# Two softmax attentions of a four-layer network: a subtraction on GpSimd for the stacked keys and queries of the first, masks of the maximum as TensorE products in the other

**Trace summary.** One profiled execution on the slowest core, in us unless ns is written; L12 is line 12 of the kernel. 1 busy time (PEld: TensorE's weight loads), 2 busy tenths in 40 slices (PEclk: granted clock), 3 DMA queues, 4 the chain that ended last, 5 costly groups with the idle time before them and its releaser, 6 DMA issues. The chain is left out here.

```text
span 2382.9 us, 38803 instructions
## 1 busy us (share of the span) xinstructions
PE 1838.4 (77%) x10676; PEld 1344.7 (56%) x10676; DVE 1639.2 (69%) x5275; ACT 1248.8 (52%) x2205; POOL 861.6 (36%) x1215
## 2 busy tenths in 40 slices
PE   5888888488466999969988898929954877659990
PEld 4666666355344777745555555518843766547770
DVE  5888888479775565467877787727755766546774
ACT  3665665266233445446655556508855222148883
POOL 3544445289214444310011111124651033331663
PEclk7999999699667999979999999959985999869995
DMA  4111110042004455510011111026632000033653
GB/s 140 28 27 26 26 26 23 14 188 110 36 27 108 146 186 169 169 27 19 23 28 32 28 30 32 23 89 197 239 112 81 5 27 27 26 108 108 215 190 109
DMA packets 94117, 192.08 MB, mean 81 GB/s; under 512 B 15372, under 2 KB 54223, under 8 KB 86816
## 3 DMA queue, kind: packets, MB, share of 16 engines
q1 hardware_dynamic: 75712, 142.38, 18.8%
q0 software_dynamic: 18272, 48.21, 6.2%
HBM read 105.04 MB, written 57.72 MB: 68 GB/s over the span
## 5 line engine op out<-in xcount | busy, mean ns | idle before, releaser
L1039 ACT ACTIVATE L_attn_probs<-L_attn_SE 128x384 f32<-128x384 f32 (+1 forms) x640 | 332.8, 537 | 332.4 <-PE L_attn_SE L849 190.7
L1148 DVE CUSTOM_DVE_ANT_0 L_attn_SM<-L_attn_SM,L_attn_max_mask 128x256 f32<-128x256 f32 (+3 forms) x1024 | 428.9, 465 | 86.3 <-PE L_attn_SM L832 70.8
L832 PE MATMUL L_attn_SM<-L_attn_k_head,L_attn_q_st 128*128 128x256 f32 (+2 forms) x1024 | 281.7, 351 | 76.0 <-DVE L_attn_mx L1148 64.7
L348 POOL TENSOR_TENSOR rstd<-ve,m_half 128x4 f32<-128x4 f32 x48 | 51.8, 1080 | 689.4 <-DVE ve L342 689.2
L839 PE MATMUL L_attn_SE<-L_attn_qm_st,L_attn_k_head 128*128 128x256 f32 (+2 forms) x1024 | 260.1, 323 | 15.9 <-DVE L_attn_qm_st L1170 14.1
L832 PEld LDWEIGHTS L_attn_SM<-L_attn_k_head,L_attn_q_st 128*128 128x128 f32 x1024 | 170.7, 195 | 170.9 <-DVE L_attn_mx L1148 137.6
L2706 POOL DMA_INDIRECT token_y<-L_ffn_ytok,L_ffn_home x184 | 195.1, 1060 | 192.6 <-DVE L_ffn_ytok L2917 145.5
L839 PEld LDWEIGHTS L_attn_SE<-L_attn_qm_st,L_attn_k_head 128*128 128x128 f32 x1024 | 168.3, 193 | 68.0 <-ACT L_attn_probs L1039 34.1
L2965 DVE TENSOR_TENSOR L_ffn_h_lo<-L_ffn_h,L_ffn_h_hi 128x512 fp32r<-128x512 f32 x216 | 150.5, 697 | 75.0 <-ACT L_ffn_h_hi L2801 71.0
L2800 ACT ACTIVATE L_ffn_h<-L_ffn_H,L_ffn_ew 128x512 f32<-128x512 f32 x216 | 149.7, 693 | 85.7 <-PE L_ffn_H L485 78.6
L769 POOL TENSOR_SCALAR_AFFINE_SELECT L_attn_probs<-L_attn_probs 128x256 f32<-128x256 f32 x256 | 105.9, 414 | 200.7 <-ACT L_attn_probs L1039 198.5
(11 more groups left out here) (430 smaller groups left out, 4716.9 us busy)
## 6 DMA issues: line engine op xcount, KB each, us to landing
L_ffn_ew<-split_w SPq DMA_DIRECT2D x47, 1026.5 KB, 5.3
split_w<-es_both POOLq DMA_DIRECT2D x34, 512.0 KB, 4.8
slot_x<-es_zero SPq DMA_DIRECT2D x8, 2080.0 KB, 10.2
L_attn_k_head<-L_attn_k_st SPq DMA_DIRECT2D x256, 64.0 KB, 2.0
L_ffn_wt<-L_ffn_weight_rows SPq DMA_DIRECT2D x8, 2048.0 KB, 7.1
x_tok<-x_new SPq DMA_DIRECT2D x48, 256.0 KB, 2.3
L_ffn_xs<-slot_x SPq DMA_DIRECT2D x46, 260.0 KB
es_raw<-in_L_ffn_w POOLq DMA_DIRECT2D x34, 256.0 KB, 4.5
```

What stands on the lines that cost most here:

```text
L832: mm = pe.matmul(SM[s % 2][:, col:col + nb * P], q_st[g % 2][:, a * P:(a + 1) * P], k_head[g][:, r, b0 * P:(b0 + nb) * P], start=k == 0, s ...
L1039: act.activation(probs[(g * N + s) % NP][:, lo:hi], SE[s % NSE][:, lo:hi], ACT.Exp).then_inc(exp_done, 1)
L1148: last = dve.tensor_tensor_reduce(SM[s % 2][:, used:used + nu * P], SM[s % 2][:, used:used + nu * P], max_mask[:, first:first + nu, :].rea ...
```

**Old kernel.**

- time, median of 3 (lowest to highest): 2383.54 us (2379.26 to 2388.31)
- the profiled execution's own time, its span: 2384.65 us, 2382.9 us
- busy: TensorE products, weight loads: 1838.4 us (77%), 1344.7 us (56%)
- busy: VectorE, ScalarE, GpSimd: 1639.2 (69%), 1248.8 (52%), 861.6 us (36%)
- the maximum of a slot's scores, line 1148, VectorE, x1024: 428.9 us, mean 465 ns; accumulator read 144.2 us, mean 141 ns
- score products for the maxima, line 832, TensorE, x1024: 281.7 us, mean 351 ns
- 128x512 f32 TENSOR_TENSOR of GpSimd, line 2277, x64: 104.1 us, mean 1657 ns
- GpSimd's seven weight transfers, line 756: issued from 26.99 to about 31 us
- first product of line 832: 31.7 us

**Computes.**

```python
def _L0_attn_ref(x, Wq, Wk, Wv, Wo):
    rel = jnp.arange(S)[:, None] - jnp.arange(S)[None, :]
    mask = jnp.where((rel >= 0) & (rel < 128), 0.0, -1e30)
    q, k, v = (proj(Wq), proj(Wk), proj(Wv))
    scores = jnp.einsum('bhqd,bhkd->bhqk', q, k) / sqrt(8) + mask
    attn = jax.nn.softmax(scores, axis=-1)
    y = jnp.einsum('bhqk,bhkd->bhqd', attn, v)
    return jnp.einsum('bsd,ed->bse', y.transpose(0, 2, 1, 3).reshape(B, S, D_MODEL), Wo)

def _L2_attn_ref(x, Wq, bq, Wk, bk, Wv, bv, Wo, bo, attn_scale):
    ...
    blk = idx // 64 * 64
    masked = (blk[:, None] >= blk[None, :]) & (idx[None, :] - idx[:, None] - 2 * (kb - qb) >= 1)
    scores = jnp.where(masked, -jnp.inf, jnp.einsum('bqhd,bkhd->bhqk', q, k) * attn_scale[0])
    attn = jax.nn.softmax(scores, axis=-1)
    ...
```

**Modification.** In the first attention the splits move from VectorE to GpSimd, and become one subtraction, `raw - raw_hi`; for this ScalarE writes `raw_hi` with a scale and bias that are nonzero only in the rows that are to be subtracted (`low_rows`). In GpSimd's queue the split of keys stands behind slot 1 and that of queries behind slot 3. In the third layer's attention the splits stay as they are; the mask of the maximum is now added by one bf16 product of 128x128 for each block of scores (`max_masks`, four for each head), and VectorE takes the maximum by a plain `tensor_reduce`.

```diff
--- before.py
+++ after.py
@@ -611,7 +611,7 @@
     N = SLOTS * GH
     NP = 8
     NSE = 3
-    MASKED = 2 if windowed else 4
+    MASKED = 2
 
 
     NV = N // GH
@@ -661,6 +661,7 @@
         w = Weights(nc, ctx, net, name, WIDTH)
         masks = sb("masks", [P, MASKS, P], BF16)
         q_bias = sb("q_bias", [P, GROUPS])
+        low_rows = [sb(f"low_rows{k}", [P, 1 + GROUPS]) for k in range(2)]
         v_t = sb("v_t", [P, CH])
         vals = sb("vals", [P, NB, HEADS, QUAD])
         v_last = sb("v_last", [P, NB, GH, DH])
@@ -670,7 +671,7 @@
         qm_st = [sb(f"qm_st{i}", [P, CH], F32R) for i in range(2)]
         k_st = [sb(f"k_st{i}", [P, CH], F32R) for i in range(2)]
         k_head = [sb(f"k_head{g}", [P, GH, CH], F32R) for g in range(GROUPS)]
-        max_mask = sb("max_mask", [P, MASKED, P])
+        max_mask = sb("max_mask", [P, MASKED, P]) if windowed else None
         mx = sb("mx", [P, HEADS, NB])
         m_rest = sb("m_rest", [P, NB, GH])
         m_stage = sb("m_stage", [P, NB, P], BF16)
@@ -776,9 +777,26 @@
                             keep_allowed(c, g, s)
                             if g == 2 and s == AT_START + 2 and lag is not None:
                                 norm.pool_root(pool, lag)
+                            if s == AT_K + 1 and (g < 2 or more):
+                                split(f"K{(g + 2) % GROUPS}", c, (c, g))
+                            if s == AT_Q + 1 and (g < 2 or more):
+                                split(f"Q{(g + 2) % GROUPS}", c)
+
+                def split(e, c, placed=None):
+
+                    g, k = int(e[1]), int(e[0] == "K")
+                    pool.wait_ge(free["A"], nth("A", e, c) + 1)
+                    if placed is not None:
+                        pool.wait_ge(k_placed[placed[1]], 16 * GH * (placed[0] + 1))
+                    dst = (k_st if k else q_st)[g % 2]
+                    pool.tensor_tensor(dst[:], raw[k][:], raw_hi[k][:].bitcast(F32), ALU.subtract).then_inc(split_ready, 1)
+
+                def split_before():
+                    for e in ("K0", "Q0", "K1", "Q1"):
+                        split(e, -1)
 
                 if gate is None:
-                    chunks(pool, lambda: None, windowed_body, lambda: norm.pool_root(pool, NC - 1), first=FIRST)
+                    chunks(pool, split_before, windowed_body, lambda: norm.pool_root(pool, NC - 1), first=FIRST)
                 else:
                     gate.pool_begin(pool)
                     norm.pool_root(pool, 0)
@@ -830,8 +848,10 @@
                     r, slot = s // SLOTS, max_slots[s % SLOTS]
                     for k, (a, b0, nb, col, u0, nu, mk) in enumerate(slot):
                         mm = pe.matmul(SM[s % 2][:, col:col + nb * P], q_st[g % 2][:, a * P:(a + 1) * P],
-                                       k_head[g][:, r, b0 * P:(b0 + nb) * P], start=k == 0, stop=k == len(slot) - 1)
-                    mm.then_inc(smax_full, 1)
+                                       k_head[g][:, r, b0 * P:(b0 + nb) * P], start=k == 0,
+                                       stop=windowed and k == len(slot) - 1)
+                    if windowed:
+                        mm.then_inc(smax_full, 1)
 
                 def exp_scores(g, s):
                     r, slot = s % GH, exp_slots[s // GH]
@@ -842,6 +862,14 @@
                     if windowed:
                         mm.then_inc(sexp_full, 1)
 
+                def max_masks(s):
+                    last = max_slots[s % SLOTS][-1]
+                    for slot in max_slots[s % SLOTS]:
+                        for k, (table, mcol) in enumerate(slot[6]):
+                            mm = pe.matmul(SM[s % 2][:, mcol:mcol + P], net.ident16[:], masks[:, table, :],
+                                           start=False, stop=slot is last and k == len(slot[6]) - 1)
+                    mm.then_inc(smax_full, 1)
+
                 def exp_masks(s):
                     last = exp_slots[s // GH][-1]
                     for slot in exp_slots[s // GH]:
@@ -853,6 +881,8 @@
                 def max_slot(c, g, s):
                     max_wait(c, g, s)
                     max_scores(g, s)
+                    if not windowed:
+                        max_masks(s)
 
                 def slots(c, g, s, c1, g1, ahead_slots):
 
@@ -1027,6 +1057,8 @@
                     bias = w.raw[:, BIAS + 4 + g:BIAS + 5 + g] if k else q_bias[:, g:g + 1]
                     scale = 1.0 if k else w.raw[:, BIAS + 10:BIAS + 11]
                     act.activation(raw[k][:], A[:], ACT.Identity, bias=bias, scale=scale)
+                    if windowed:
+                        bias, scale = low_rows[k][:, 1 + g:2 + g], low_rows[k][:, 0:1]
                     act.activation(raw_hi[k][:], A[:], ACT.Identity, bias=bias, scale=scale).then_inc(free["A"], 1)
 
                 def exps(c, g, s):
@@ -1100,7 +1132,7 @@
                 w.act_split(act)
                 if gate is not None:
                     gate.act_begin(act)
-                act.wait_ge(bias_ready, 1)
+                act.wait_ge(bias_ready, 2)
                 act.activation(net.spare[:, 0:1], w.raw[:, 0:1], ACT.Exp)
                 chunks(act, before, body, after, first=FIRST)
 
@@ -1140,11 +1172,15 @@
                     dve.wait_ge(smax_full, i * N + s + 1)
                     if s == 0:
                         wait(dve, m_staged, i)
-                    if not isinstance(i, int):
+                    if windowed and not isinstance(i, int):
                         settle(dve, net)
                     for a, b0, nb, col, u0, nu, mk in slot:
                         used = col + (u0 - b0) * P
-                        first = MASKED - nu if windowed else 0
+                        first = MASKED - nu
+                        if not windowed:
+                            last = dve.tensor_reduce(mx[:, GH * g + r, a:a + 1], SM[s % 2][:, used:used + nu * P],
+                                                     AX.X, ALU.max)
+                            continue
                         last = dve.tensor_tensor_reduce(SM[s % 2][:, used:used + nu * P], SM[s % 2][:, used:used + nu * P],
                                                         max_mask[:, first:first + nu, :].rearrange("p n k -> p (n k)"),
                                                         1.0, NEG * 2, ALU.add, ALU.max,
@@ -1197,14 +1233,16 @@
                     dve.tensor_tensor(a_lo[:], B[:], a_hi[:].bitcast(F32), ALU.subtract).then_inc(free["B"], 1)
 
                 def before():
-                    split("K0", -1)
-                    split("Q0", -1)
+                    if not windowed:
+                        split("K0", -1)
+                        split("Q0", -1)
                     for s in range(N):
                         maximum(0, 0, s)
-                        if s == 2:
+                        if s == 2 and not windowed:
                             split("K1", -1)
                         if s == 4:
                             values(-1)
+                        if s == 4 and not windowed:
                             split("Q1", -1)
                     stage_max(0, 0)
                     add_max("T0", -1)
@@ -1229,7 +1267,7 @@
                                 gate.dve_choose(dve, lag2)
                             if s == AT_PLACE and g == 1 and lag2 is not None:
                                 gate_place("", c, lag2)
-                            if s == AT_K + 1 and (g < 2 or more):
+                            if s == AT_K + 1 and (g < 2 or more) and not windowed:
                                 split(f"K{g2}", c, (c, g))
                             if s == AT_START + 1 and g == 1 and lag is not None:
                                 attn_lower(c, lag)
@@ -1241,7 +1279,7 @@
                                 norm.dve_lo(dve, lag, B, nth("B", "X", c))
                             if s == AT_V + 1 and g == 3 and more:
                                 values(c)
-                            if s == AT_Q + 1 and (g < 2 or more):
+                            if s == AT_Q + 1 and (g < 2 or more) and not windowed:
                                 split(f"Q{g2}", c)
                             if s == 2 and g == 0:
                                 values_last(c - 1 if lag is not None else -1, i)
@@ -1273,14 +1311,17 @@
 
                 dve.tensor_scalar(q_bias[:], w.raw[:, BIAS:BIAS + 4], w.raw[:, BIAS + 10:BIAS + 11], None,
                                   ALU.mult).then_inc(bias_ready, 1)
-                dve.wait_ge(masks_loaded, 16)
+                dve.wait_ge(bias_ready, 1)
+                low_q, low_k = net.const[:, 0:1], net.const[:, 1:2]
+                dve.tensor_scalar(low_rows[0][:, 0:1], w.raw[:, BIAS + 10:BIAS + 11], low_q, -1.0, ALU.mult, ALU.mult)
+                dve.tensor_scalar(low_rows[0][:, 1:], q_bias[:], low_q, -1.0, ALU.mult, ALU.mult)
+                dve.tensor_scalar(low_rows[1][:, 0:1], low_k, -1.0, None, ALU.mult)
```

(7 more changed lines are left out.)

**Forecast.** VectorE's queue was taken to be short in the first attention, TensorE the fuller engine in the third layer's. Terms: -24 (splits) + 5 (start) - 10 (third layer) = -29 us, giving 2355 us, range 2322 to 2395.

**Effect.** The kernel now needs 1.1% less time.

The changed kernel takes 2355.8 us (median of 4, 2352.58 to 2358.61); the kernel before took 2381.4 us on the same chip (median of 4). The ratio is 0.9885, 95% interval 0.9859 to 0.991: 1.15% faster, some 26 us. The profiled execution of the changed kernel took 2352.58 us, its span is 2350.9 us.

What follows compares the result with a forecast made beforehand.

Steps and rivals of the forecast that it cites:

- the third layer's terms: Third layer's attention: VectorE loses 72 us of accumulator reads, TensorE gets 50 us of products; most gain paid back, -10 us.
- The start: Start of the first attention: first splits stand behind GpSimd's seven weight transfers, an estimated +5 us.
- Moved splits: First attention: 64 splits of 0.75 us, 48 us, leave VectorE; GpSimd comes close to TensorE's load, so half counted, -24 us.
- Mask products: Third layer's attention: 512 added products on TensorE load weights for 0.098 us each, 50 us in all.
- Faster maxima: Third layer's attention: 512 maxima each lose a 0.141 us accumulator read, 72 us of VectorE; weight loads' 41.9 us waits shrink.
- the strongest case that the prediction made for a slower kernel: TensorE paces third layer, 50 us arrive whole; crowded GpSimd holds first attention's gain to 15 us: 2419 us; slower at 0.15.

**Why the prediction was right in its sum, and wrong in the third layer's terms.**

The prediction said 2355 us, 29 us less; 2355.8 us was measured, 26 us less. The main cause of the gain is the first attention's steady part, in which VectorE no longer makes the splits: the 31 groups between its first and last output copies take 348.1 us where they took 370.3, -22.2 us. The start gives 8.8 us of it back, and the third layer's attention adds -10.1 us for a reason that was not foreseen. Point by point:

**Moved splits: half of 48 us, right in size, its reason a part of the truth.** The prediction took 64 splits of 0.75 us off VectorE and counted half of them, -24 us, since GpSimd would be crowded by 3.3 us of subtractions a group. It is -22.2 us, and the two subtractions take 2.6 us (1.28 each). That the half came out is luck in good part: with GpSimd relieved to its old load (one of its two zeroing instructions a slot left out of the changed kernel) a sequence fell by only 1.34 us, from 46.2, and the same relief gave 0.45 us in the kernel before. Crowding therefore costs about 8 x 0.9 = 7 us of the 26 that are missing from 48. The rest shows as a wait that changed sides. VectorE's wait for TensorE's scores in 80 to 380 us, before and after:

```profile
DVE L_attn_SM L1148 <- PE L_attn_SM L832: 16.0, 26, 0.8
```

```profile
DVE L_attn_SM L1184 <- PE L_attn_SM L850: 31.5, 81, 0.8
```

VectorE waited 16.0 us for scores and now waits 31.5, while TensorE's weight loads still wait 36.1 us for maxima (56.9 before). They hand two score banks back and forth, so time freed on one side is partly spent waiting for the other. That this takes the remaining 19 us is read from these waits; a third bank wasn't tried.

**The start: +5 us forecast, +8.8 us measured.** The prediction saw that the first splits, now on GpSimd, would stand behind seven weight transfers in GpSimd's queue, and counted the queue alone. The missed step is what follows: the copies of the keys then leave 5.7 us later, at 31.5 us, and behind 4.47 MB of weights in the DMA engines, so that the first score product starts at 41.1 us and not at 31.7. With the four first splits back on VectorE it started at 31.69 us and the first attention ended 9 us earlier. That the first VectorE instruction, a scaling of a 128x4 tile, took 6.76 us in the profiled changed kernel isn't the cause, for it took 1.53 us in four other executions that start with the same code, and the first product came at 41.9 to 42.6 us in them. The kernel before is close to the same cliff: in one execution of its start (with GpSimd relieved later on) that scaling stood until GpSimd's memsets were over, 6.76 us again, the copies left at 29.2 us, and the first product started at 40.8 us. The Trainium skill, "SBUF — State Buffer", section "SBUF: two separate sides", says that GpSimd and some forms of VectorE's instructions share one pair of ports, which whoever comes first holds for a whole instruction. The trace agrees in part: the tile was done within 0.1 us of the end of a memset each time, but of the first, the second or the fourth (1.53, 3.27 and 6.76 us), so that it stood through more than one instruction.

**Mask products: 50 us forecast, 20 us measured.** The sum of their weight loads (512 x 0.098 us) was taken as their price. With them left out the third layer's attention took 526.3 us and not 546.6, so they cost 20 us. The other 30 us didn't lengthen the stage; weight loads overlap products, and TensorE had waits there, and how much went into which wasn't separated.

**Faster maxima: forecast to win 60 us (the 50 us of the products and 10 more); in fact worth about 5 us.** The prediction named 72 us of accumulator reads on VectorE. Without the products the changed kernel's stage took 526.3 us, and that of the kernel before, written out so that its loop costs nothing, 531.5 us: 5 us is what the faster maxima are worth by themselves. With the changed kernel written out as well it took 548.9 us: the exchange of the maxima, products and faster reduction together, loses 17 us (15 by the two prices). Freed VectorE time is worth little where TensorE is busy 253 to 272 of 280 us, as it is in the two written-out kernels. This is the step that failed, and the strongest case that the prediction made for a slower kernel, that TensorE sets the pace there, had the direction of this exchange, though not its size.

**What turned the loss into -10 us: the loop.** Nothing in the prediction speaks of it. The kernel before, its third layer's attention written out and nothing else changed, spent 25 us less in it (556.8 to 531.5 us), and a group of the former loop took 15.40 us and not 16.62. The changed kernel gained nothing in the same way (546.6 us with its loop, 548.9 written out). So the change took nearly the whole price of the loop away, by what it shortens in the body on VectorE: 64 accumulator reads and 48 signals less an iteration. Removing the signals alone is worth 4 us (with them back the stage took 550.8 us). The visible parts of the rest are a wait of VectorE of 2.5 us that nothing released at each of the loop's four branches back (10.1 us in all), 25 code packets in 310 us where the changed kernel has 3, and a TensorE whose granted clock fell behind three of the four waits from 1.00 to between 0.58 and 0.71, towards the lower of its two levels of 1.2 and 2.4 GHz, after 4 us in which TensorE was busy for only 2.0 to 2.7 us. Behind the fourth wait, after 2.1 us busy of 4, it stayed at 1.00. In another execution of the same third layer the mean clock was 0.99 and not 0.97, and the stage was only 2 us shorter, so the clock is a small part. The waits and the signals together are 14 of the 25 us; how the other 11 are made up stays open. The Trainium skill, "Runtime: NRT & Kernel Launch", section "Instruction fetch mechanics", says that a taken branch whose target isn't among the pages of code at hand must fetch it first, and stalls. The trace agrees in kind: the waits come at the branches back, and they and most of the packets are gone when the body is shorter, also with the 48 signals back in it. Written out, the kernel before has 16 packets in that time and no wait. That the body's size does it, and not the custom instruction as such, wasn't tried: the cause of the waits is argued, the price of the loop is measured.

The sum came out because -10 us was right for that stage while its terms were not: masks at 20 and not 50 us, faster maxima at 5 and not 60 us, and 25 us from the loop that nobody had counted (-5 + 20 - 25 = -10). That part is luck.

**What to carry to other kernels.**

Look for waits that nothing releases at the branch of a hardware loop, and write the loop out once to price it: here four waits of 2.5 us stood for a loop that cost 25 us. The groups written out beside the loop are only a hint, since they differ in other work: 16.6 against 14.6 us in the kernel before, but also 15.85 against 15.07 in the changed kernel, whose loop costs nothing. A change to the number of instructions in such a body can be worth more than its busy time says. Take the price of extra TensorE work from a run without it, not from the sum of its weight loads. A split or copy that feeds the first transfers must not be put behind bulk transfers in a queue, for it then waits for their bytes too.

**What the runs showed of the hardware that was not expected.**

- A tile of 128x4 elements took VectorE 6.76 us in two executions (1.53 and 3.27 us in others) while GpSimd ran four memsets of 128x2048, 1.8 us each; it ended within 0.1 us of the fourth, first or second of them.
- A 2.5 us wait of VectorE at a loop's branch was followed by 4 us at a granted TensorE clock of 0.58 to 0.71 in three of the loop's four branches back, and the loop's price of 25 us is well over its four waits (10.1 us).
- Copies of 64 KB that left SyncE's queue 5.7 us later, behind 4.47 MB of GpSimd's weight transfers, let the first product start 9.4 us later (41.1 us against 31.7).
- A 128x512 fp32 subtraction from two SBUF tiles took GpSimd 1.28 us, 0.69 us on VectorE; another one of the same shape in this kernel takes GpSimd 1.66 us.
